# Cross-attention and product-key experts on eight cores: ctx merged into the key and value weights and loaded by ScalarE, the spread matrix loaded later, and a new order of work

### Which function is being tuned?

```python
def _L0_xattn_ref(query, key_, value, W_Q, b_Q, W_K, b_K, W_V, b_V, W_O, b_O):
    ...
    Q = split_heads(query @ W_Q.T + b_Q)
    K = split_heads(key_ @ W_K.T + b_K)
    V = split_heads(value @ W_V.T + b_V)
    scores = jnp.einsum('bhqd,bhkd->bhqk', Q, K) / jnp.sqrt(jnp.float32(D_K))
    weights = jax.nn.softmax(scores, axis=-1)
    attn = jnp.einsum('bhqk,bhkd->bhqd', weights, V)
    attn = attn.transpose(0, 2, 1, 3).reshape(b, -1, D_MODEL)
    out = attn @ W_O.T + b_O
    return out

def _L0_ffn_ref(x, norm_w, wq, keys, expert_down, expert_up):
    ...
    x_norm = x * inv * norm_w
    q = (x_norm @ wq).reshape(B, T, HEADS, 2, DIM_KEY)
    sim = jnp.einsum('bthpd,hkpd->pbthk', q, keys)
    s1, i1 = jax.lax.top_k(sim[0], K)
    s2, i2 = jax.lax.top_k(sim[1], K)
    all_idx = (i1[..., :, None] * NUM_KEYS + i2[..., None, :]).reshape(B, T, HEADS, K * K)
    all_scores = (s1[..., :, None] + s2[..., None, :]).reshape(B, T, HEADS, K * K)
    final_scores, pk = jax.lax.top_k(all_scores, K)
    final_idx = jnp.take_along_axis(all_idx, pk, axis=-1)
    hidden = jnp.einsum('btd,bthkd->bthk', x_norm, expert_down[final_idx])
    hidden = jax.nn.gelu(hidden, approximate=False) * jax.nn.relu(final_scores)
    return jnp.einsum('bthk,bthkd->btd', hidden, expert_up[final_idx])

x = x + _L0_xattn_ref(_layernorm(x), ctx, ctx, W_Q, b_Q, W_K, b_K, W_V, b_V, W_O, b_O)
x = x + _L0_ffn_ref(_layernorm(x), norm_w, wq, keys, expert_down, expert_up)
```

### Which lines change?

- ctx is loaded once per token of ctx (64 columns per batch) and stands behind the key and value weights in `for_kv`, one transfer. Before, it was a transfer of its own, with each batch's 64 columns twice. The value projection is two matmuls of 64 rows where it was one of 128.
- ScalarE's queue carries for_q, then for_kv. SyncE's carries both halves of x, then for_out, keysT, wqT, downT and up.
- GpSimd issues the load of spread after keysT and wqT have landed.
- Rows of x and out go to partitions as `(p t)` where it was `(t p)`: a partition takes two neighbouring rows.
- Every engine's list has a new order, `PLACES` and `KEEP_WARM` are new (33 zeros matmuls in the table where there were 26), and there are 8 warm-ups, not 7. ScalarE's two heads of a tile are 1 and 5, not 1 and 4.

The beginnings of the lists stand for the whole of them here; the table of banks is left out.

```diff
...
-ACT_HEADS = ((1, 4), (1, 4), (1, 4), (1, 4))
+ACT_HEADS = ((1, 5), (1, 5), (1, 5), (1, 5))
 
 DVE_HEADS = tuple(tuple(h for h in range(RH) if h not in a) for a in ACT_HEADS)
 
-DVE_LAST = (3, 7, 3, 7)
+DVE_LAST = (4, 6, 2, 3)
 
...
-FOR_KV = COL_PAIR_MASK + 2
+COL_CTX = COL_PAIR_MASK + 2
+FOR_KV = COL_CTX + BATCHES * CTX
...
-WARM_UPS = 7
+WARM_UPS = 8
 
 KEEP_WARM = {
-    ('kv', 0): 2, ('norm', 2): 1, ('norm', 3): 1, ('pairs', 0, 0): 3, ('pairs', 0, 3): 2, ('pairs', 0, 7): 1,
-    ('pairs', 1, 1): 3, ('pairs', 1, 6): 1, ('pairs', 3, 5): 2, ('proj', 2): 1, ('q', 0): 1, ('scores', 0, 0): 1,
-    ('scores', 1, 0): 2, ('sims', 3): 1, ('simsT', 1, 1): 3, ('y', 2): 1,
+    ('folded',): 1, ('hidden', 0): 1, ('kv', 1): 3, ('norm', 3): 2, ('pairs', 0, 0): 4, ('pairs', 0, 1): 1,
+    ('pairs', 0, 4): 1, ('pairs', 0, 5): 2, ('pairs', 1, 0): 1, ('pairs', 1, 1): 2, ('pairs', 1, 5): 1,
+    ('pairs', 1, 6): 1, ('pairs', 1, 7): 2, ('pairs', 2, 1): 1, ('pairs', 3, 1): 2, ('proj', 3): 1, ('q', 1): 1,
+    ('sims', 1): 1, ('simsT', 1, 1): 3, ('simsT', 2, 1): 1, ('y', 2): 1,
 }
 
...
-def xattn_peer_kernel(nc, x, for_kv_in, ctxT_in, for_q_in, for_out_in, wqT_in, keysT_in, downT_in, up_in, spread_in, out):
+def xattn_peer_kernel(nc, x, for_kv_in, for_q_in, for_out_in, wqT_in, keysT_in, downT_in, up_in, spread_in, out):
...
+        ctxT = for_kv[:, COL_CTX:COL_CTX + BATCHES * CTX].rearrange("p (b k) -> p b k", k=CTX)
...
-        x_v = x.rearrange("b (t p) d -> b p t d", p=P)
-        out_v = out.rearrange("b (t p) d -> (b t) p d", p=P)
+        x_v = x.rearrange("b (p t) d -> b p t d", t=BATCH_TILES)
+        out_v = out.rearrange("b (p t) d -> b t p d", t=BATCH_TILES)
...
                 pe.wait_ge(for_kv_loaded, 16)
-                pe.wait_ge(ctx_loaded, 16)
-                pe.matmul(ps[:, 0:CTX], wkT, ctxT[:, b, 0:CTX], start=True, stop=True)
-                give(pe.matmul(ps[:, CTX:CTX + D], ctxT[:, b, :], wvT, start=True, stop=True), "kv", b)
+                pe.matmul(ps[:, 0:CTX], wkT, ctxT[:, b, :], start=True, stop=True)
+                for half in range(2):
+                    mm = pe.matmul(ps[half * CTX:(half + 1) * CTX, CTX:CTX + D], ctxT[:, b, :], wvT, start=True, stop=True)
+                give(mm, "kv", b)
 
...
-            warm_up(); project_kv(0); turn_y(1); turn_y(0); project_q(0); project_kv(1); score(0); project_q(1)
-            turn_y(2); score(1); turn_scores(0, 0); turn_scores(0, 1); project_q(2); attend(0, 0); attend(0, 1)
-            turn_scores(1, 0); score(2); fold_keys(0); turn_attn(0); turn_scores(1, 1); fold_keys(1); project_out(0)
-            attend(1, 0); fold_keys(2); fold_keys(3); turn_y(3); attend(1, 1); project_q(3); turn_norm(0)
-            turn_folded(); turn_attn(1); score(3); turn_scores(2, 1); project_out(1); turn_scores(2, 0)
...
+            warm_up(); project_kv(1); turn_y(0); project_kv(0); turn_y(1); project_q(0); project_q(1); score(0)
+            turn_y(2); score(1); turn_scores(0, 0); fold_keys(0); fold_keys(1); fold_keys(2); turn_scores(0, 1)
+            attend(0, 0); project_q(2); attend(0, 1); turn_scores(1, 1); turn_scores(1, 0); turn_attn(0); score(2)
+            project_out(0); turn_y(3); attend(1, 0); fold_keys(3); project_q(3); attend(1, 1); turn_folded(); score(3)
+            turn_attn(1); turn_norm(0); turn_scores(2, 0); project_out(1); similarities(0); turn_scores(2, 1)
+            attend(2, 0); turn_scores(3, 0); attend(2, 1); turn_sims(0, 1); turn_scores(3, 1); turn_attn(2)
+            turn_norm(1); turn_sims(0, 0); project_out(2); attend(3, 0); similarities(1); attend(3, 1); pair(0, 1)
+            pair(0, 5); turn_sims(1, 1); lower(0, 1); lower(0, 5); turn_attn(3); turn_sims(1, 0); project_out(3)
+            turn_norm(2); pair(0, 6); pair(0, 0); lower(0, 6); similarities(2); lower(0, 0); pair(0, 3); turn_norm(3)
...
             sp.dma_start(x_in[:, 0:BATCH_TILES, :], x_v[0]).then_inc(x_loaded[0], 16)
-            sp.dma_start(for_kv[:], for_kv_in).then_inc(for_kv_loaded, 16)
-            sp.dma_start(ctxT[:], ctxT_in).then_inc(ctx_loaded, 16)
             for b in range(1, BATCHES):
                 tiles = slice(b * BATCH_TILES, (b + 1) * BATCH_TILES)
                 sp.dma_start(x_in[:, tiles, :], x_v[b]).then_inc(x_loaded[b], 16)
+            sp.dma_start(for_out[:], for_out_in).then_inc(for_out_loaded, 16)
             sp.dma_start(keysT[:], keysT_in).then_inc(routing_loaded, 16)
             sp.dma_start(wqT[:], wqT_in).then_inc(routing_loaded, 16)
             sp.dma_start(downT[:], downT_in).then_inc(down_loaded, 16)
             sp.dma_start(up[:], up_in).then_inc(up_loaded, 16)
             for t in OUT_ORDER:
                 was_drained(sp, "out", t)
-                sp.dma_start(out_v[t], y_out[:, t, :]).then_inc(out_stored, 16)
+                sp.dma_start(out_v[t // BATCH_TILES, t % BATCH_TILES], y_out[:, t, :]).then_inc(out_stored, 16)
...
             def load():
                 act.dma_start(for_q[:], for_q_in).then_inc(for_q_loaded, 16)
-                act.dma_start(for_out[:], for_out_in).then_inc(for_out_loaded, 16)
+                act.dma_start(for_kv[:], for_kv_in).then_inc(for_kv_loaded, 16)
 
...
-            set_up(); copy_y(0); copy_q(0); copy_y(1); copy_q(1); copy_y(2); exps(0, 0); exps(0, 1); copy_q(2)
-            exps(1, 0); copy_attn(0); exps(1, 1); copy_y(3); copy_folded(); copy_x1(0); copy_q(3); copy_attn(1)
...
+            copy_y(0); set_up(); copy_y(1); copy_q(0); copy_q(1); copy_y(2); exps(0, 0); exps(0, 1); copy_q(2)
+            exps(1, 1); copy_attn(0); exps(1, 0); copy_y(3); copy_folded(); copy_q(3); copy_sim_w(); copy_attn(1)
...
+            def load_spread():
+                pool.wait_ge(routing_loaded, 32)
+                pool.dma_start(spread[:], spread_in).then_inc(spread_loaded, 16)
...
-            pool.dma_start(spread[:], spread_in).then_inc(spread_loaded, 16)
             pool.wait_ge(pool_step, step(nc.gpsimd.memset(neg_half[:], -0.5)))
-            inverse_root(0, 0); inverse_root(0, 1); set_up(); inverse_root(0, 2); add_bias(2); inverse_root(0, 3)
-            add_bias(0); inverse_root(1, 0); add_bias(1); inverse_root(1, 1); split(0); add_bias(3); pair_cands(0, 0)
-            inverse_root(1, 2); pair_cands(0, 1); pair_cands(1, 0); split(1); inverse_root(1, 3); pair_cands(1, 1)
-            add_more(0, 1); split(2); pair_cands(2, 1); pair_cands(2, 0); pair_cands(3, 0); split(3); add_more(1, 1)
-            pair_cands(3, 1); add_more(2, 1); add_more(3, 1)
+            inverse_root(0, 0); inverse_root(0, 1); set_up(); add_bias(1); inverse_root(0, 2); add_bias(2)
+            load_spread(); add_bias(0); inverse_root(0, 3); inverse_root(1, 0); inverse_root(1, 1); add_bias(3)
+            split(0); pair_cands(0, 0); pair_cands(0, 1); split(1); inverse_root(1, 2); pair_cands(1, 0)
+            add_more(0, 1); inverse_root(1, 3); split(2); pair_cands(1, 1); pair_cands(2, 1); pair_cands(2, 0)
+            add_more(1, 1); split(3); pair_cands(3, 0); pair_cands(3, 1); add_more(2, 1); add_more(3, 1)
...
-            norm_in(0); norm_in(1); scale_in(0); scale_in(1); norm_in(2); block_kv(0); block_kv(1); scale_in(2)
-            find_peak(0, 0); find_peak(0, 1); shift_scores(0, 0); shift_scores(0, 1); find_peak(1, 0); norm_in(3)
-            shift_scores(1, 0); find_peak(1, 1); shift_scores(1, 1); divide(0); scale_in(3); find_peak(2, 1)
-            find_peak(2, 0); shift_scores(2, 0); norm_attended(0); shift_scores(2, 1); scale_attended(0); divide(1)
...
+            norm_in(0); norm_in(1); scale_in(0); scale_in(1); norm_in(2); norm_in(3); block_kv(0); block_kv(1)
+            scale_in(2); find_peak(0, 0); shift_scores(0, 0); find_peak(0, 1); shift_scores(0, 1); find_peak(1, 1)
+            find_peak(1, 0); shift_scores(1, 1); scale_in(3); shift_scores(1, 0); divide(0); find_peak(2, 1)
+            find_peak(2, 0); shift_scores(2, 1); norm_attended(0); shift_scores(2, 0); divide(1); scale_attended(0)
...
-        turned = np.asarray(ctx_1024)[mine].transpose(2, 0, 1)
-        arrays = {"x": np.asarray(x)[mine], "ctxT": np.concatenate([turned, turned], axis=2), **shared}
+        turned = np.asarray(ctx_1024)[mine].transpose(2, 0, 1).reshape(D, BATCHES * CTX)
+        for_kv = np.concatenate([wk, wv, column(L0_xattn_b_K), head_mask, pair_mask, turned], axis=1)
+        arrays = {"x": np.asarray(x)[mine], "for_kv": for_kv, **shared}
...
```

More of the change, by code:

```diff
@@ L83 @@
 PLACES.update({("kv", *at): b for at, b in {
-    (0,): 0, (1,): 2}.items()})
-PLACES["folded",] = 4
-PLACES["sim_w",] = 0
+    (0,): 2, (1,): 0}.items()})
+PLACES["folded",] = 5
+PLACES["sim_w",] = 5
 PLACES.update({("y", *at): b for at, b in {
-    (0,): 2, (1,): 1, (2,): 2, (3,): 3}.items()})
+    (0,): 1, (1,): 3, (2,): 0, (3,): 6}.items()})
 PLACES.update({("q", *at): b for at, b in {
-    (0,): 3, (1,): 3, (2,): 6, (3,): 3}.items()})
+    (0,): 1, (1,): 3, (2,): 4, (3,): 6}.items()})
 PLACES.update({("scores", *at): b for at, b in {
```

(84 more changed lines are left out.)

18 lines of the change are left out of this document (removed), and 6 rows, old and new, of the table PLACES.

### Where does the old version spend its time?

How to read it: one execution, slowest core, us unless ns; L and a number is a source line. 1 busy time by engine, 2 the same in 40 slices (tenths; PEclk the granted TensorE clock), 3 DMA queues, 4 the chain that set the end, 5 groups by cost and what they waited for, 6 DMA issues and landing times.

```text
span 104.1 us, 1889 instructions; the slowest of 8 cores (102.4 to 104.4 us)
## 1 busy us (share of the span) xinstructions
PE 92.3 (89%) x562; PEld 61.8 (59%) x569; DVE 79.8 (77%) x299; ACT 67.2 (64%) x95; POOL 41.8 (40%) x101
## 2 busy tenths in 40 slices
PE   5904998999999999789987798899999999999991
PEld 2204656878776957555553356436853875838990
DVE  1321399895498999399899999999999749599951
ACT  3300324235676736999999999798979979794300
POOL 4261301304059699497998999000710080000000
PEclk9999999999999976999999999999999999999999
DMA  1999880000000000000000000000000000000000
GB/s 46 175 268 319 274 338 17 0 6 0 0 0 3 6 3 0 3 0 0 3 0 6 0 0 0 0 0 0 0 25 0 9 5 20 0 0 0 0 24 27
DMA packets 2425, 4.11 MB, mean 39 GB/s; under 512 B 240, under 2 KB 1776, under 8 KB 2288
## 3 DMA queue, kind: packets, MB, share of 16 engines
q1 hardware_dynamic: 1984, 3.15, 9.9%
q0 software_dynamic: 144, 0.52, 1.8%
q10 hardware_dynamic: 288, 0.33, 1.3%
HBM read 3.74 MB, written 0.26 MB: 38 GB/s over the span
## 4 chain that ended last, share of the span: by engine, by line
PE 52%; DVE 11%; POOL 10%; ACT 9%; DMA 7%; issue 7%; SPq 1%; DVEq 0%; POOLq 0%
PE psum L428 9%; PE psum L438 9%; DMA ctxT<-in_ctxT 7%; PE psum L457 7%; ACT below L592 5%; PE psum L447 4%; PE psum L418 4%; PE psum L373 3%; DVE sorted L786 3%; PE psum L359 3%; POOL sims_hl L657 2%; POOL probsT L695 2%; PE psum L349 2%; POOL cands L681 2%; DVE peak L759 2%
## 5 line engine op out<-in xcount | busy, mean ns | idle before, releaser
L592 ACT ACTIVATE below<-psum,best 128x1024 bf16<-128x1024 f32 x32 | 34.3, 1123 | 2.8 <-PE psum L428 2.5
L825 DVE SCALAR_TENSOR_TENSOR probsT<-psum,probsT 128x1024 f32<-128x1024 f32 x24 | 28.7, 1219 | 2.4 <-PE psum L438 1.2
L428 PE MATMUL psum<-spread,simsT 128*128 128x512 f32 x64 | 24.2, 476 | 0.8 <-DVE probsT L825 0.5
L438 PE MATMUL psum<-below,below_ident 128*128 128x512 bf16 x58 | 17.8, 383 | 1.5 <-ACT below L592 0.7
L695 POOL TENSOR_TENSOR probsT<-probsT,scores 128x1024 f32<-128x1024 f32 x4 | 9.5, 2371 | 16.4 <-ACT probsT L599 8.5
L428 PEld LDWEIGHTS psum<-spread,simsT 128*128 128x128 f32 x64 | 11.2, 193 | 7.7 <-DVE probsT L825 2.9
L642 POOL TENSOR_SCALAR var_eps<-mean_var 128x1 f32<-128x1 f32 x8 | 1.5, 191 | 21.7 <-DVE mean_var L717 21.6
L438 PEld LDWEIGHTS psum<-below,below_ident 128*128 128x128 bf16 x64 | 4.5, 98 | 8.5 <-ACT below L592 6.2
L284 PE MATMUL psum<-zeros 128*128 128x512 bf16 x25 | 8.8, 423 | 0.3
L418 PEld LDWEIGHTS psum<-xnT,downT 128*128 128x128 f32 x64 | 7.9, 197 | 1.2 <-DVE probsT L825 0.4
L418 PE MATMUL psum<-xnT,downT 128*128 128x128 f32 x64 | 8.2, 282 | 0.0
(11 more groups left out here) (83 smaller groups left out, 160.6 us busy)
## 6 DMA issues: line engine op xcount, KB each, us to landing
wqT<-in_wqT SPq DMA_DIRECT2D x1, 1024.0 KB, 10.8
spread<-in_spread POOLq DMA_DIRECT2D x1, 512.0 KB, 7.7
downT<-in_downT SPq DMA_DIRECT2D x1, 512.0 KB, 11.5
up<-in_up SPq DMA_DIRECT2D x1, 512.0 KB, 11.9
x_in<-in_x SPq DMA_DIRECT2D x2, 128.0 KB, 5.2
keysT<-in_keysT SPq DMA_DIRECT2D x1, 256.0 KB, 7.9
out<-y_out SPq DMA_DIRECT2D x4, 64.0 KB, 1.5
for_out<-in_for_out ACTq DMA_DIRECT2D x1, 192.0 KB, 5.8
```

What stands on the lines that cost most here:

```text
L428: mm = pe.matmul(ps[:, s * BANK:(s + 1) * BANK], simsT[:, t, h, :], spread[:, s * BANK:(s + 1) * BANK], start=True, stop=False, skip_group ...
L438: mm = pe.matmul(bank(b + s), below_ident[:], below[:, b // 2, s * BANK:(s + 1) * BANK], start=False, stop=True, skip_group_check=True)
L592: nc.scalar.activation(below[:, p.bank // 2, :], p.ps[:], ACT.Relu, scale=-1.0, bias=best[:, t, h, TOP - 1:TOP]).then_inc(below_ready[p.ba ...
L825: ins = nc.vector.scalar_tensor_tensor(kept(t), p.ps[:], 0.0, kept(t), ALU.max, ALU.add)
```

### How fast was the old version?

| | before |
|---|---|
| median of 3 runs | 107.31 us (106.77 to 107.62) |
| the profiled execution | 106.36 us |
| its span, slowest core | 104.4 us |
| TensorE matmul busy | 92.3 us |
| VectorE busy | 79.8 us |
| ScalarE busy | 67.2 us |
| GpSimd busy | 41.8 us |
| HBM read | 3.74 MB |

### Did it help?

Faster: a run takes 6.1% less time than it did.

The kernel after takes 100.9 us (median, 99.45 to 102.35) against 107.04 us before in the same comparison: 6.1 us less. The ratio is 0.9388 with a 95% interval of 0.9258 to 0.9518, so 6.1% faster. In some executions of each of these kernels one or a few cores run several us longer than the rest; the medians count these executions and the ratios leave them out, so a ratio is not the quotient of two medians. The slowest core's span in the profiled execution falls from 104.4 to 97.6 us. The range of the forecast ended at 101.8 us.

The account below looks back on a forecast made before the run. The prediction took the first 10 us as bound by transfers and the rest by work, with TensorE all but full. It summed 107.3 - 3.9 + 0.5 + 0.3 = 104.2 us and predicted 104.0 us, between 101.8 and 106.4.

Parts of the forecast that it names:

- its sum: Whole kernel: 107.3 us before, minus 3.9 at the start, plus 0.5 stall, plus 0.3 zeros matmuls, giving 104.2 us.
- The start is bound by transfers, and for_kv with ctx, second in ScalarE's queue, lands at about 6.5 us: Kernel start: for_kv issued at 1.2 us lands at about 6.5, moving the first projection from 9.9 to about 6.7 us.
- for_out lands at 8 to 8.5 us, and the scores hang on it: First tile: scores need v_blocks, hence for_out, third in SyncE's queue, put at 8 to 8.5 us.
- The first scores move from 13.9 to near 10 us, 3.9 us off the start, and this is passed on: First tile: scores near 10 us rather than 13.9; TensorE, all but full behind, passes on the 3.9 us.
- One more warm-up and more zeros matmuls cost 0.3 us: TensorE: one warm-up and seven further zeros matmuls lie mostly in waits, charged 0.3 us.
- keysT and wqT are wanted before they land, a stall of 0.5 us: At fold_keys, about 12.5 us: wqT lands at about 13 us, a stall of some 0.5 us.
- The work is the same, and a new order can only open gaps: Behind the start: same work, VectorE simply starts earlier; the earlier start is passed on unless the new order opens gaps.
- something that could get worse: TensorE, 30 to 96 us: 4.1 us of gaps could grow by 5.2, giving 108.6 us; slower by over 1% had chance 0.08.
- 0.8 us were charged and not paid: Costs set against the earlier start: 0.5 us stall for wqT at fold_keys and 0.3 us for added zeros matmuls.

### Why was the prediction wrong?

The prediction said 104.0 us (101.8 to 106.4), faster with a chance of 0.83. The kernel became faster, but took 100.9 us for 107.0. The main cause of the gain is that the first projection starts 3.4 us sooner (median of the eight cores, 5.85 us for 9.25) and that TensorE runs at full speed within about 1 us of it, where it ran at half speed for 3.5 to 8.8 us before; so the attention of the first tile starts 4.1 us sooner (13.46 for 17.55). A new order that is 1.65 us shorter from there to the end gives the rest. Two steps of the prediction failed: its sum had no term for TensorE's speed behind the first projection, and it put the new order at nothing to gain.

Point by point:

- **"The start is bound by transfers, and for_kv with ctx, second in ScalarE's queue, lands at about 6.5 us": right.** On the slowest core it was issued at 1.16 us and took 5.4.
- **"for_out lands at 8 to 8.5 us, and the scores hang on it": wrong, and of no consequence.** It was issued at 1.64 us and landed at 7.1, and only GpSimd waited for it (0.95 us), not TensorE.
- **"The first scores move from 13.9 to near 10 us, 3.9 us off the start, and this is passed on": the right direction, too small, and the step that failed first.** The slowest core's scores start at 9.33 us, 4.6 sooner, and its first attention 5.2 us sooner (13.81 for 19.03). The prediction let 3.3 us pass from the first projection to the scores, where 2.8 were needed, and left the stretch from the scores to the attention as long as before, where it shrank from 5.1 to 4.5 us. Before, this work ran at half speed until about 16.5 us: a zeros matmul behind the first projection took 0.63 us, and after it takes 0.39. On seven of the eight cores before, TensorE had not reached full speed with its 9 zeros matmuls, and then it stood still for 3.4 to 4.7 us, waiting for ctxT; on the eighth it had, stood still for 4.1 us, and the granted clock then read 0.50 from 9 to 16 us. With nothing changed but 24 warm-ups for 7, the kernel before took 104.48 us for 106.75, ratio 0.9788 (0.9699 to 0.9877): 2.3 us. And with the warm-ups and the three zeros matmuls taken out of the kernel after, it took 104.45 us for 100.9. The prediction could not see this in its rows: on the slowest core the column of the granted clock read 1.00 from 14 to 30 us, though a zeros matmul at 15.67 us took 0.63 us, and "15.88 us busy of 16.00" counts work at half speed as busy. The Trainium skill, TensorE: Matmul & The Clock Gate, section "What's actually happening", says that the throttled state is the default and that activity releases it. The run without early zeros agrees: there, behind a first projection at 6.59 us, a zeros matmul took 0.61 us at 10.01 us and 0.63 us at 15.55 us, and from 18 us on TensorE's work took as long as in the kernel after. One traced core does not fit so simply: in the new order with the old transfers, core 3 was busy without a gap from 16 to 28 us at a granted clock of 0.50.
- **"One more warm-up and more zeros matmuls cost 0.3 us": the wrong sign for the two ahead of the projection.** The transfers of the change alone, under the old zeros and the old order, gave 104.94 us, ratio 0.9808 (0.973 to 0.9886), since on the slowest core TensorE ran at half speed until about 16.5 us. With one more warm-up and one more zeros matmul ahead of the projection, every core of the traced execution reached the attention by 13.9 us, where the slowest had needed 17.7, and that execution took 102.26 us. Three others took 104.6 to 106.4 us, so that time is not had each time, and why is not known; but over four executions 6 of 32 cores needed 101 us or more, for 17 of 32 without the two. The six further ones, later in the kernel, were not tried by themselves.
- **"keysT and wqT are wanted before they land, a stall of 0.5 us": did not happen.** wqT landed 9.2 us after its issue at 2.58, at 11.8 us, and fold_keys started at 12.52 us without waiting for it.
- **"The work is the same, and a new order can only open gaps": the other step that failed.** From the first attention to the last mix every kernel with the old order needs 80.3 us on cores with a full clock, every kernel with the new one 78.6 to 78.7. The new order with the old transfers took 105.71 us, ratio 0.9894 (0.9822 to 0.9966), 1.0 us faster by itself: there the attention started 0.6 us later, and with the new transfers it did not (13.46 us in the kernel after, 13.42 with the old order). Of the 1.65 us, 1.2 lie before the similarities of the first tile, which start 9.35 us behind the attention for 10.56; 0.8 us of that are the three fold_keys (a product of keysT and wqT) that now stand ahead of the attention. TensorE's gaps before, 4.2 us of 82, could have been read as room; the prediction used them only as something that could get worse.

In sum, the prediction's 104.2 is 3.3 us above the measured 100.9, 0.3 of it because it started from 107.3 and before took 107.04 beside it. The steps are read from the two profiled executions, where the slowest core's span fell by 6.8 us for the 3.1 of the sum. Of the 3.7 between them, 1.3 are the start up to the first attention of the slowest core (5.2 for 3.9), 0.8 us were charged and not paid, and 1.6 us of order were left out. The medians fell by only 6.1 us: in each of the kernel's three other executions one or two cores needed 99.0 to 100.5 us, where the profiled one had none above 97.6. No trace says why.

The parts help each other. Alone, the transfers gave 1.9%, 17 more warm-ups 2.1% and the order 1.1%, together 5.1%; the change, with two more zeros matmuls ahead of the projection where that run had 17, gave 6.1%. With intervals of 0.7 to 1.3 points to either side of each of these, the difference of 1.0 is not clear of the noise; what shows it is the traces. The transfers gave little alone because the time is that of the slowest of eight cores, and there TensorE ran at half speed. Holding spread back belongs to them: issued at the start again, it left for_kv alone but delayed for_out by 2.4 us, the scores waited 2.1 us for the value blocks, and the attention started at 18.05 us for 13.81.

What stays open: why the old order loses the clock a second time, near 38 us, on two of eight cores (0.63 from 36 to 40 us on core 0, 1 us longer to the end). In the traced execution of the kernel after no core lost it, but the new order is not safe from such losses: with the old transfers two cores stayed at half speed until about 29 us, and with spread at the start one until about 26 us, each 3.6 to 3.8 us longer from attention to last mix. No run took this apart. Nor was it tried which of the merged ctx, the other queue and the new row order of x makes the first transfers land sooner; only spread was moved alone.

### What carries over to other kernels?

When a wait at the start gets shorter, price the work behind it at the speed that it will have afterwards, and take the duration of one fixed small matmul on either side of the wait to see which speed that is. Filling the wait with zeros matmuls was worth 2.3 us here, no less than the 1.8 us of moving the transfers without it. It is not quite free: on five of the eight cores after, the first projection starts at 5.85 us right behind the zeros, without a wait for for_kv; only the three others, the slowest among them, waited for it. And since the slowest core sets the time, look at the first milestones on all cores, not at their median. For a new order in fixed lists, the time from an early milestone to the last instruction, core by core, isolates it to a tenth of a microsecond on cores that keep their clock, where whole executions differ by one or more.

### What did the runs show of the hardware that was not expected?

- The granted clock of the profile can read 1.00 while TensorE runs at half speed. With the transfers alone, core 3 reads 1.00 in every stage from 0 to 18 us, and its zeros matmul takes 0.63 us at 13.26 us. The slowest core before reads 1.00 from 8 to 20 us, with the same 0.63 us at 11.33, 13.35 and 15.67 us. The duration of the matmul told it, not the clock's column.
- The length of a wait did not tell which core would be slow. With the transfers alone, all cores had about 4 us of zeros matmuls (from 1.18 to about 5.2 us). Core 3 then waited 1.79 us and ran at half speed until about 16.5 us, core 1 waited 0.33 us and did so until about 13.5 us, and core 5 waited 1.15 us and ran at full speed. Core 5 reached the first attention at 13.43 us, core 1 at 15.64, core 3 at 17.70.
- TensorE can stay at half speed while it is busy. In the new order with the old transfers, core 3 was busy for all of 16 to 28 us at a granted clock of 0.50, and its attention started at 20.74 us for 18.13 in the median.
- In the kernel after with spread at the start, a wait of 2.14 us at 8.5 us, after the full speed had been reached, was followed by matmuls at half speed until about 17.8 us: a zeros matmul took 0.39 us at 7.93 us and 0.61 us at 11.54 us on the same core.
